# Attention and mixture-of-experts kernel on one core: the copy of the queries' high part moved behind the range shift on ScalarE

## The chip, the cores and the metric

One core of a Trainium2 chip runs the whole program. The metric is the device time of the run in microseconds (us). The engines are TensorE (PE, whose weight loads are shown apart as PEld), VectorE (DVE), ScalarE (ACT), GpSimd (POOL) and SyncE (SP, which issues most DMAs). Each takes its own instructions in the order in which they are written, and waits on semaphores for the others.

## The reference

`x` has the shape (4, 256, 128), and so has the context. Both are normalised over the last axis. The first layer is cross-attention with 16 heads of 64, whose queries come from `x` and whose keys and values come from the context followed by `x` (512 keys for each of 4 batches). The second layer is a mixture of 64 experts with 8 chosen per token, and a shared expert. Cut to what matters here:

```python
q = ln @ Wq ; k, v = split(concat([xn, ln]) @ Wkv)      # 16 heads of 64
sim = einsum('bhid,bhjd->bhij', q * 64**-0.5, k)         # 256 queries x 512 keys, per batch and head
attn = softmax(where(mask, sim, -max))
out = einsum('bhij,bhjd->bhid', attn, v) @ Wout          # then layer_norm, and + x
# experts: h = silu(x @ W_up[e]); y = h @ W_down[e]; sum over the 8 chosen e, weighted by sigmoid
```

## The kernel before

**Stages.** An opening loads weights and tokens, turns them, and makes the values. A loop over 32 steps makes the attention: step `i` is one pair of heads (`i // 4`) of one batch (`i % 4`). Then come the output's normalisation and the routing, and a loop over 32 tiles of experts. The change touches the 32 steps alone.

**One step.** A step has four score tiles of 128 queries x 512 keys (two heads x two halves of the queries). Numbers are kept in two parts, a high and a low one, so that three matmuls make one product (`three`, L712 to L714). The key projection is folded into the queries: `queries` multiplies the tokens by a matrix for each head and pair (`w_all`) and leaves 128 x 512 numbers in PSUM bank 7. A quarter of a pair's queries is made per step: two heads x two halves of the batches. ScalarE copies them to `q_hi` (L568, `q_high`), and VectorE subtracts this from PSUM to give `q_lo` (L1208, `q_low`). Both are read by the scores of a later step.

**Orders written by hand.** No scheduler moves anything. In step `i` the engines do this, in this order:

- TensorE: four score tiles (L712 to L714; tile t waits for the mask pass of the tile three before), `turn_last` (L837, transposes of the fourth probability tile of step i-1), `spread_inverse(i-2)` (L826, eight small matmuls that spread the inverse row sums over bank 7), `attend(i-2)` (L811, 24 matmuls), `project(i-3)` (L845), `queries` (L712 to L714 on `w_all`).
- VectorE: `normalise_out(i-3)` (L1194), the mask passes of tiles 0 and 1 (L1171, which also find the minimum), `q_low` (L1208), the mask passes of tiles 2 and 3, `take_inverse` (L1187, a copy of bank 7), `invert` (L1180), `last_low` (L1199).
- ScalarE: `q_high` (L568), `shift_range(i, 0)` (L554, makes the bias of tiles 0 and 1 from their minima), `exp` of tiles 0 and 1 (L546), `last_high` (L562), `shift_range(i, 2)`, `exp` of tiles 2 and 3.
- GpSimd: for the tiles 0 to 2 a cast of the probabilities to 16 bits (L391) and the rest that is left (L393). SyncE issues a DMA that transposes each (L321).

**Bank 7 ties these together.** The queries and the spread inverse use the same bank in turn. So `spread_inverse(i-2)` waits until `q_low` has read the queries that lie there:

```python
pe.wait_ge(s_rinv, i + 1)
pe.wait_ge(s_qlo, min(i + 5, STEPS))
```

With `i` as the argument of that call, that is the `q_low` of the step in which it stands. There are 28 steps, 2 to 29, in which `q_high` and `q_low` stand. The queries of step `i` come at the end of TensorE's step, ahead of the scores of step i+1, and are copied by ScalarE in step i+1.

Of the kernel before, what the change touches and what calls it, by code (L numbers as in the profile page):

```python
# [42 lines left out]
def xattn_moe(nc, x, ctx_in, mask, g_x, b_x, g_l, b_l, wq, wkv, wout, g_o, b_o,  # L43
# [9 lines left out]
    PAIRS = INNER // (2 * DH)  # L53
    SCALE = DH ** -0.5
    E, _, FF = w_up.shape
    FT = E * FF // P
    TILES = 2 * QT
# [4 lines left out]
    with stack:  # L62
# [400 lines left out]
        def _(act):  # L463
# [74 lines left out]
            def exp(i, t):  # L538
                act.wait_ge(s_bias, i * 2 + t // 2 + 1)
                if i and t < DMA_TILES:  # L540
                    act.wait_ge(s_plo, (i - 1) * DMA_TILES + t + 1)
                elif i:
                    act.wait_ge(s_lastT, i)
                if i >= 2 and t == 0:
                    act.wait_ge(s_rinv, i - 1)
                act.activation(prob[:, t, :], sc[:, t, :], ACT.Exp, bias=p_bias[:, t:t + 1],  # L546
                               scale=-1.0, accum_out=p_sum[:, i % 2, t:t + 1]).then_inc(s_exp, 1)

            def shift_range(i, t):

                act.wait_ge(s_masked, i * TILES + t + 2)
                if i:
                    act.wait_ge(s_exp, (i - 1) * TILES + t + 2)
                act.activation(p_bias[:, t:t + 2], neg_max[:, t:t + 2], ACT.Identity, bias=ln_range[:, 0:1])\  # L554
                    .then_inc(s_bias, 1)

            def last_high(i):

                act.wait_ge(s_lastT, i + 1)
                if i >= 2:  # L560
                    act.wait_ge(s_av, i - 1)
                act.activation(pT[:, i % 2, LAST_TILE // QT, 0:KT, LAST_TILE % QT, :],  # L562
                               ps[:, TURN_BANK, :].rearrange("p (j c) -> p j c", j=KT), ACT.Copy).then_inc(s_lastThi, 1)

            def q_high(c, quarter, bank=Q_BANK):
                act.wait_ge(s_q, c + 1)
                head, half = quarter % 2, quarter // 2
                act.activation(q_hi[:, head, half * 512:(half + 1) * 512], ps[:, bank, :],  # L568
                               ACT.Copy).then_inc(s_qhi, 1)
# [29 lines left out]
                act.activation(rs[:, cut], tmp[:, 0, cut], ACT.Sqrt).then_inc(s_std2, 1)  # L599

            for i in range(1, STEPS):
                if 2 <= i <= STEPS - B + 1:
                    q_high(i + 2, (i - 2) % B)
                shift_range(i, 0)
                exp(i, 0)
                exp(i, 1)
                last_high(i - 1)
                shift_range(i, 2)
                exp(i, 2)
                exp(i, 3)  # L610
# [817 lines left out]
```

## Time and profile before

| | |
|---|---|
| runs | 407.39, 408.2, 408.39 us |
| median | 408.2 us |
| profiled execution: its own time, and its span in the trace | 407.39 us, 405.6 us |
| TensorE / VectorE / ScalarE / GpSimd busy, share of the span | 89% / 73% / 66% / 63% |
| attention steps 3 to 29, each | 6.4 us |

Times in the rows are microseconds from the start of the span. The busy shares are means over stages with different limits. The attention steps fill the stretch from about 63 to 270 us.

### The profile page before, as it was taken

Reading aid. Unit: us, or ns where it says so; the run is one execution under the profiler, and the core shown is the slowest. Engines: PE = TensorE matmul, PEld = TensorE weight load, DVE = VectorE, ACT = ScalarE, POOL = GpSimd, SP = SyncE. Lnnn points to the kernel's source line nnn. Section 1 sums busy time; section 2 is a strip of 40 time slices with the busy share of each in tenths; the row PEclk is TensorE's granted clock in tenths of the full one; section 3 lists DMA queues with packets and bytes.
Section 4 is the critical chain, followed back from the end, with each engine's and each line's share of the span. In section 5 each row is a group of like instructions: output and inputs, shape, how many; then the busy total and the mean of one; then the engine's idle time right before and its main releaser. Section 6 shows DMA issues by size and latency. Waiting matters only on the chain.

```text
span 405.6 us, 7755 instructions
## 1 busy us (share of the span) xinstructions
PE 362.5 (89%) x2353; PEld 283.6 (70%) x2353; DVE 295.9 (73%) x700; ACT 267.3 (66%) x539; POOL 257.4 (63%) x347
## 2 busy tenths in 40 slices
PE   3578978999999999999999999732799999999996
PEld 2456755888888888888888888521566777777774
DVE  2788787786777768677686877538677777778895
ACT  3768886857768677686867767603586666666681
POOL 4214133869789788878878878723126777766691
PEclk9999999999999999999999999965599999999999
DMA  7300041797977999699696799940000000000001
GB/s 240 84 0 2 0 78 22 126 159 138 183 131 126 172 137 190 109 138 175 113 182 123 134 153 142 161 116 0 2 0 2 0 0 0 0 0 0 2 0 52
DMA packets 121123, 34.38 MB, mean 85 GB/s; under 512 B 110977, under 2 KB 120705, under 8 KB 121089
## 3 DMA queue, kind: packets, MB, share of 16 engines
q1 hardware_dynamic: 120656, 32.39, 45.7%
q10 hardware_dynamic: 432, 1.57, 1.2%
q8 instruction: 17, 0.28, 0.3%
q14 instruction: 18, 0.14, 0.1%
HBM read 8.26 MB, written 0.52 MB: 22 GB/s over the span
## 4 chain that ended last, share of the span: by engine, by line
PE 71%; ACT 8%; DVE 8%; DMA 6%; POOL 4%; issue 3%; SPq 0%; DVEq 0%; POOLq 0%; ACTq 0%
PE ps L712 15%; PE ps L714 15%; PE ps L713 15%; PE ps L811 8%; PE ps L845 4%; DMA pT<-p 4%; PE ps L826 4%; PE ps L953 4%; PE ps L837 3%; DMA tok<-in_ctx 2%; POOL p L393 2%; DVE v L1216 2%; ACT v L576 2%; POOL p L391 2%; ACT prob L546 1%
## 5 line engine op out<-in xcount | busy, mean ns | idle before, releaser
L393 POOL TENSOR_TENSOR p<-prob,p 128x512 f16<-128x512 f32 x96 | 111.8, 1165 | 7.7
L1171 DVE CUSTOM_DVE_ANT_0 sc<-ps,mask_add 128x512 f32<-128x512 f32 x128 | 85.7, 688 | 30.6 <-PE ps L714 29.7
L546 ACT ACTIVATE prob<-sc,p_bias 128x512 f32<-128x512 f32 x128 | 91.5, 716 | 4.1 <-POOL p L393 2.0
L391 POOL CAST p<-prob 128x512 f16<-128x512 f32 x96 | 58.6, 610 | 51.5 <-ACT prob L546 35.8
L554 ACT ACTIVATE p_bias<-neg_max,ln_range 128x2 f32<-128x2 f32 x64 | 18.5, 290 | 52.8 <-DVE neg_max L1171 52.8
L1368 DVE TENSOR_TENSOR h<-h,ps 128x1024 f32<-128x1024 f32 (+1 forms) x32 | 39.1, 1221 | 19.0 <-PE ps L953 17.8
L811 PE MATMUL ps<-pT,v 128*64 128x256 f16 x768 | 47.6, 273 | 3.8 <-issue 3.8
L712 PE MATMUL ps<-kv_hi,q_hi 128*128 128x512 f32 x128 | 50.5, 395 | 0.1
L714 PE MATMUL ps<-kv_hi,q_lo 128*128 128x512 f32 x128 | 50.2, 392 | 0.0
L713 PE MATMUL ps<-kv_lo,q_hi 128*128 128x512 f32 x128 | 50.0, 391 | 0.0
L811 PEld LDWEIGHTS ps<-pT,v 128*64 128x64 f16 x768 | 42.1, 110 | 4.3 <-issue 4.3
L666 ACT ACTIVATE h<-ps 128x1024 f32 (+1 forms) x32 | 32.8, 1027 | 16.7 <-PE ps L714 16.7
L418 POOL CAST wu_hi<-wup_s 128x128 fp32r (+1 forms) x30 | 25.8, 859 | 24.5 <-PE ps L714 24.2
L673 ACT ACTIVATE h_hi<-h 128x1024 fp32r (+1 forms) x26 | 27.6, 1062 | 13.1 <-PE ps L714 12.0
L1372 DVE TENSOR_TENSOR h_lo<-h,h_hi 128x1024 fp32r<-128x1024 f32 x26 | 31.8, 1224 | 0.0
L845 PE MATMUL ps<-ao,wo_s 128*128 128x256 f32 x64 | 23.4, 449 | 6.3 <-DVE ao L1194 6.3
L712 PE MATMUL ps<-xf_hi,wu_hi 128*128 128x512 f32 x60 | 28.5, 475 | 0.0
L712 PEld LDWEIGHTS ps<-kv_hi,q_hi 128*128 128x128 f32 x128 | 24.1, 188 | 5.9 <-DVE neg_max L1171 0.5
L713 PEld LDWEIGHTS ps<-kv_lo,q_hi 128*128 128x128 f32 x128 | 24.0, 188 | 5.3
L714 PEld LDWEIGHTS ps<-kv_hi,q_lo 128*128 128x128 f32 x128 | 24.0, 188 | 5.1
L1199 DVE TENSOR_TENSOR pT<-ps,pT 128x512 f16<-128x512 f32 x32 | 22.1, 690 | 7.3 <-ACT pT L562 7.3
L1216 DVE SCALAR_TENSOR_TENSOR v<-ps,range_v,v 128x512 f16<-128x512 f32 x32 | 22.7, 747 | 6.5 <-ACT v L576 6.4
(197 smaller groups left out, 785.0 us busy)
## 6 DMA issues: line engine op xcount, KB each, us to landing
wup_s<-in_L_ffn_W_up SPq DMA_DIRECT2D x8, 256.0 KB, 3.4
wdn_s<-in_L_ffn_W_down SPq DMA_DIRECT2D x8, 256.0 KB, 3.8
pT<-p SPq DMA_TRANSPOSE x96, 3.1
wkv_s<-in_L_xattn_Wkv ACTq DMA_DIRECT2D x2, 512.0 KB, 7.0
x_in<-in_x SPq DMA_DIRECT2D x2, 256.0 KB, 8.1
wq_s<-in_L_xattn_Wq ACTq DMA_DIRECT2D x1, 512.0 KB, 7.6
tok<-in_ctx SPq DMA_DIRECT2D x4, 128.0 KB, 8.1
wo_s<-in_L_xattn_Wout SPq DMA_DIRECT2D x1, 512.0 KB, 5.1
```

What stands on the lines that cost most here:

```text
L391: pool.tensor_copy(p16[:, t, 0, :], prob[:, t, :]).then_inc(s_phi, 1)
L393: pool.tensor_tensor(p16[:, t, 1, :], prob[:, t, :], p16[:, t, 0, :], ALU.subtract).then_inc(s_plo, 1)
L546: act.activation(prob[:, t, :], sc[:, t, :], ACT.Exp, bias=p_bias[:, t:t + 1], scale=-1.0, accum_out=p_sum[:, i % 2, t:t + 1]).then_inc(s_ ...
L666: act.activation(h_all[:, bass.ds(f * T, T)].rearrange("p (a c) -> p a c", a=2), ps[:, U_BANK + 2 * u:U_BANK + 2 * u + 2, :], ACT.Silu).th ...
L712: pe.matmul(o, a_hi, b_hi, start=start, stop=False, skip_group_check=skip)
L713: pe.matmul(o, a_hi, b_lo, start=False, stop=False, skip_group_check=skip)
L714: return pe.matmul(o, a_lo, b_hi, start=False, stop=stop, skip_group_check=skip)
L811: mm = pe.matmul(ps[cut, AV_BANK, 0:S], v16[:, b * KT + j, v, pair * P + head * DH:pair * P + (head + 1) * DH], pT[:, i % 2, head, p * KT ...
L845: pe.matmul(ps[:, OUT_BANK + at // 512, at % 512:at % 512 + S], wo_s[:, pair, :], ao[:, :], start=False, stop=False, skip_group_check=True ...
L1171: return dve.tensor_tensor_reduce(sc[:, t, :], ps[:, SCORE_BANK + (i * TILES + t) % SCORE_BANKS, :], mask_add[:, i % B, :], -SCALE, -LEAST ...
L1368: dve.tensor_tensor(hv, hv, ps[:, CW_BANK:CW_BANK + 2, :], ALU.mult).then_inc(s_h, 1)
L1372: dve.tensor_tensor(h_lo[:, u, :], h_all[:, bass.ds(f * T, T)], h_hi[:, u, :].bitcast(F32), ALU.subtract)\
```

## The change

In steps 2 to 29, `shift_range(i, 0)` is written ahead of `q_high` on ScalarE, and no longer behind it. Nothing is added or taken out, and no wait or buffer is changed.

```diff
             for i in range(1, STEPS):
+                shift_range(i, 0)
                 if 2 <= i <= STEPS - B + 1:
                     q_high(i + 2, (i - 2) % B)
-                shift_range(i, 0)
                 exp(i, 0)
                 exp(i, 1)
                 last_high(i - 1)
```

On ScalarE, at step 3, this stood there before (`prob` and `p_sum` are the results of `exp`, and the names in brackets are the semaphores that an instruction waits for):

```order
L546 ACTIVATE prob,p_sum<-sc,p_bias 128x512 [waits s_lastT,s_bias]
L568 ACTIVATE q_hi<-ps 128x512 [waits s_q]
L554 ACTIVATE p_bias<-neg_max,ln_range 128x2 [waits s_exp,s_masked]
L546 ACTIVATE prob,p_sum<-sc,p_bias 128x512 [waits s_rinv,s_plo,s_bias]
L546 ACTIVATE prob,p_sum<-sc,p_bias 128x512 [waits s_plo,s_bias]
L562 ACTIVATE pT<-ps 128x4x128 [waits s_av,s_lastT]
```

The copy to `q_hi` waits only for the queries' matmuls there. On the same engine, at the same place, in the changed kernel:

```order
L546 ACTIVATE prob,p_sum<-sc,p_bias 128x512 [waits s_lastT,s_bias]
L554 ACTIVATE p_bias<-neg_max,ln_range 128x2 [waits s_exp,s_masked]
L568 ACTIVATE q_hi<-ps 128x512 [waits s_q]
L546 ACTIVATE prob,p_sum<-sc,p_bias 128x512 [waits s_rinv,s_plo,s_bias]
L546 ACTIVATE prob,p_sum<-sc,p_bias 128x512 [waits s_plo,s_bias]
L562 ACTIVATE pT<-ps 128x4x128 [waits s_av,s_lastT]
```

The copy now stands behind an instruction that waits for the mask passes of tiles 0 and 1 (`s_masked`). The orders of TensorE and VectorE are the same in both kernels. On TensorE, at step 3, these rows stand in both, from the last score tile to the next step's queries:

```order
L712 MATMUL ps<-kv_hi,q_hi 128x512 [waits s_masked]
L713 MATMUL ps<-kv_lo,q_hi 128x512
L714 MATMUL ps<-kv_hi,q_lo 128x512
L837 MATMUL ps<-ident,prob 128x128 [waits s_lastTlo,s_exp]
L837 MATMUL ps<-ident,prob 128x128 x3
L826 MATMUL ps<-ident,p_rinv 64x128 [waits s_rbsb,s_qlo,s_rinv]
L826 MATMUL ps<-ident,p_rinv 64x128 x3
L811 MATMUL ps<-pT,v_78 64x256 [waits s_lastTlo,s_turned2,s_ao,s_turned1,s_turned0]
L811 MATMUL ps<-pT,v_78 64x256 x23
L845 MATMUL ps<-ao,wo_s 128x256 [waits s_ao]
L712 MATMUL ps<-kv_hi,w_all 128x512 [waits s_rbsb]
```

Nothing moved there. The first L826 row has the wait for `s_qlo`, and all rows below it stand behind that wait.

## Rows read from the trace of the kernel before

**Rows 1.** The page: busy time by engine, and the first line of the last-ended chain.
```profile
PE 362.5 (89%) x2353; PEld 283.6 (70%) x2353; DVE 295.9 (73%) x700; ACT 267.3 (66%) x539; POOL 257.4 (63%) x347
...
PE 71%; ACT 8%; DVE 8%; DMA 6%; POOL 4%; issue 3%; SPq 0%; DVEq 0%; POOLq 0%; ACTq 0%
```

**Rows 2.** Busy time by stretch: start:end, length, each engine's busy us, clock, DMA.
```profile
20.00:25.00 5.00, 3.75 (x15) 3.13 (x14) 4.62 (x20) 2.24 (x6) 0.00 (x0) 1.00 0.00 0
...
50.00:55.00 5.00, 2.32 (x9) 1.46 (x9) 3.05 (x6) 3.58 (x8) 3.62 (x5) 1.00 0.45 84
...
74.40:240.50 166.10, 165.92 (x1377) 137.77 (x1376) 123.27 (x338) 119.12 (x312) 135.90 (x157) 1.00 0.86 147
```

**Rows 3.** Timeline of one step: start, length, engine, line, operation, [idle before, releaser].
```profile
157.13 0.60 ACT L568 ACTIVATE q_hi<-ps 128x512 fp32r<-128x512 f32 x1
...
157.99 0.69 DVE L1171 CUSTOM_DVE_ANT_0 sc<-ps,mask_add 128x512 f32<-128x512 f32 x1 [1.03 <-PE ps L714]
...
159.28 0.69 DVE L1208 TENSOR_TENSOR q_lo<-ps,q_hi 128x512 fp32r<-128x512 f32 x1
159.40 0.29 ACT L554 ACTIVATE p_bias<-neg_max,ln_range 128x2 f32<-128x2 f32 x1 [1.68 <-DVE neg_max L1171]
...
159.73 0.72 ACT L546 ACTIVATE prob<-sc,p_bias 128x512 f32<-128x512 f32 x1
...
160.18 0.41 PEld L826 LDWEIGHTS ps<-ident,p_rinv 128*64 128x64 f32 x8 [0.17 <-issue]
...
161.76 0.69 DVE L1199 TENSOR_TENSOR pT<-ps,pT 128x512 f16<-128x512 f32 x1 [0.15 <-ACT pT L562]
```

**Rows 4.** Groups by line over the whole span: count | busy, mean ns | idle before.
```profile
L568 ACT ACTIVATE q_hi<-ps 128x512 fp32r<-128x512 f32 x32 | 19.0, 595 | 0.9
L554 ACT ACTIVATE p_bias<-neg_max,ln_range 128x2 f32<-128x2 f32 x64 | 18.5, 290 | 52.8 <-DVE neg_max L1171 52.8
```

**Rows 5.** Timeline of the step at 164 us, whose mask pass came late.
```profile
166.05 0.69 DVE L1208 TENSOR_TENSOR q_lo<-ps,q_hi 128x512 fp32r<-128x512 f32 x1
...
166.81 0.45 PEld L826 LDWEIGHTS ps<-ident,p_rinv 128*64 128x64 f32 x8 [0.39 <-issue]
```

**Rows 6.** Timeline of step 2, the first step with a copy to q_hi.
```profile
69.57 0.57 ACT L568 ACTIVATE q_hi<-ps 128x512 fp32r<-128x512 f32 x1
69.78 0.08 DVE L1171 DVE_READ_ACCUMULATOR2_ANT neg_max<- 128x1 f32 x1
...
70.05 0.28 ACT L554 ACTIVATE p_bias<-neg_max,ln_range 128x2 f32<-128x2 f32 x1
...
70.18 0.69 DVE L1208 TENSOR_TENSOR q_lo<-ps,q_hi 128x512 fp32r<-128x512 f32 x1 [0.32 <-ACT q_hi L568]
...
70.98 0.45 PEld L826 LDWEIGHTS ps<-ident,p_rinv 128*64 128x64 f32 x8 [0.52 <-issue]
```

**Rows 7.** Timeline of ScalarE in the opening: a shift, and an unrelated copy behind it.
```profile
51.95 0.30 ACT L554 ACTIVATE p_bias<-neg_max,ln_range 128x2 f32<-128x2 f32 x1 [1.42 <-DVE neg_max L1171]
52.15 1.25 ACT L576 ACTIVATE v<-ps,range_v 128x512 f16<-128x512 f32 x2
```

**Rows 8.** Timeline of TensorE's weight loads: L826 in steps 3 and 29.
```profile
77.02 0.41 PEld L826 LDWEIGHTS ps<-ident,p_rinv 128*64 128x64 f32 x8 [0.17 <-issue]
...
243.61 0.41 PEld L826 LDWEIGHTS ps<-ident,p_rinv 128*64 128x64 f32 x8 [0.17 <-issue]
```

**Rows 9.** Timeline of the last steps: exp and GpSimd of step 29, later GpSimd waits, last attend.
```profile
240.36 0.61 POOL L391 CAST p<-prob 128x512 f16<-128x512 f32 x1 [0.89 <-DMA pT<-p]
...
243.16 0.72 ACT L546 ACTIVATE prob<-sc,p_bias 128x512 f32<-128x512 f32 x1
...
244.04 0.61 POOL L391 CAST p<-prob 128x512 f16<-128x512 f32 x1
...
249.88 0.61 POOL L391 CAST p<-prob 128x512 f16<-128x512 f32 x1 [0.39 <-DMA pT<-p]
...
252.59 0.61 POOL L391 CAST p<-prob 128x512 f16<-128x512 f32 x1 [0.85 <-DMA pT<-p]
...
266.18 1.67 PE L811 MATMUL ps<-pT,v 128*64 128x256 f16 x24 [3.79 <-issue]
```

## The prediction, made before the changed kernel was run

> **What bounds the kernel now.** I read the busy shares first [rows 1]. TensorE leads with 89%, and the chain that ended last lies on it for 71% of the span. Then I read the stretch of the attention steps in the view of busy time by stretch [rows 2]. From 74.4 to 240.5 us TensorE is busy 165.92 of 166.10 us, at the full granted clock. The other engines have room there: ScalarE is busy 119.12 us and VectorE 123.27. So a step costs what TensorE's queue costs. From step 3 to step 29 the same instruction returns after (243.61 - 77.02) / 26 = 6.41 us [rows 8]. Any time that TensorE must wait inside a step is added to that step. The question is whether the move on ScalarE makes TensorE wait.
>
> Next comes the timeline of one step [rows 3]. The copy to q_hi runs at 157.13, while ScalarE would idle anyway: behind it, the engine still waits 1.68 us for the minima of tiles 0 and 1. The shift runs at 159.40. VectorE starts q_lo at 159.28, right behind its second mask pass, because q_hi is long there. It ends at 159.97. TensorE's next user of that bank, L826, starts at 160.18. That is close. The code makes L826 wait for this very q_lo, and in the step where q_lo ended late, at 166.74, L826 started at 166.81 with 0.39 us idle before it and not the usual 0.17 [rows 5]. So the wait binds 0.07 us after q_lo's end, and in a normal step q_lo has only 160.18 - 159.97 - 0.07 = 0.14 us to spare.
>
> **What the move does to the copy.** Nothing is added, so there is only the new order to cost. The copy can now start only behind the shift, which itself waits for the mask pass of tile 1. The copy loses its place in idle time. Its own wait, for the queries' matmuls, is met long before. The new chain in a step, counted from the start of the shift:
>
> - Shift to copy: 0.20 us. In the opening, a copy that doesn't need the shift's result starts 52.15 - 51.95 = 0.20 after it [rows 7]. The other bound is 0.33, the distance of an exp that does need it (159.73 - 159.40) [rows 3]. The copy doesn't read the bias, so I take 0.20.
> - The copy: 0.60 us [rows 3, 4]. Directly behind other work it took 0.57 [rows 6].
> - Copy's end to q_lo: 70.18 - (69.57 + 0.57) = 0.04 us, in the one step where q_lo did wait for it [rows 6].
> - q_lo: 0.69 us [rows 3].
> - Its end to L826: 0.07 us [rows 5]; in step 2 it was 70.98 - 70.87 = 0.11 [rows 6].
>
> The sum is 0.20 + 0.60 + 0.04 + 0.69 + 0.07 = 1.60 us from the shift to L826. Before, it was 160.18 - 159.40 = 0.78 [rows 3]. TensorE therefore waits **0.82 us more in each such step**. By the bounds of the terms it is 0.79 (0.57 for the copy) to 0.99 (0.33 and 0.11). The mask pass that starts this chain depends on scores that TensorE makes before the wait, so nothing in the step starts earlier to repay it. Everything behind L826 on TensorE (attend, project, queries, the next step's scores) is late by the same 0.82, and so is the next step's shift. The loss is paid again in each step.
>
> Steps 3 to 29 have this form, 27 of them. Step 2 differs: there the copy ran just before the shift and q_lo already waited for it [rows 6]. The minima of tile 1 were read by 69.86. The shift then starts at about 69.90, and L826 at 69.90 + 1.60 = 71.50 in place of 70.98, so 0.52 more.
>
> **What else moves.** VectorE's queue has four passes behind q_lo. Tiles 2 and 3 are masked about 1 us later. The scores that wait for these masks are the second and third of the next step, over 3 us away. The spread inverse is taken from bank 7 after them, and the queries that wait for it are late themselves. The subtraction in L1199, which starts at 161.76 now, comes some 0.9 us later. VectorE idles 1.03 us ahead of a step's first mask pass, so it costs nothing [rows 3]. On ScalarE the first exp now follows the copy. It starts at 0.20 + 0.60 - 0.09 = 0.71 after the shift (instructions in a row overlap by 0.09: in step 2 the shift starts at 70.05 and the copy ends at 70.14 [rows 6]) and not 0.33 after it, so 0.38 later. ScalarE's idle 1.68 us ahead of the shift takes that [rows 3]. GpSimd needs three times 1.8 us, 5.4 of a step that grows to 7.2, so it gains room. These are covered. If VectorE's cover were gone, the price would be the 0.9 us of a late L1199 per step, which the next step's masks would pass on.
>
> **The tail of the attention.** The last attend waits 3.79 us for the transposed probabilities, which come from GpSimd and DMA, not from TensorE [rows 9]. So a part of TensorE's loss could be hidden there. I follow it from step 29. The scores of step 29 are late by step 2 and 26 further steps: 0.52 + 26 x 0.82 = 21.8 us. Its first exp is 0.38 later still: 22.2. Before, that exp ended at 243.88, and GpSimd took it at 244.04. The same distance, 0.16, lies between an exp and a GpSimd that waited for it, so GpSimd had no backlog there. From 244.04 to 266.18 it was the pace of GpSimd and DMA, and steps 30 and 31 have no copy. I take that stretch as unchanged. So the loss at the last attend is 22.2, and TensorE's own loss, 22.7, stays inside its 3.79 us of idle. The three DMA waits of GpSimd in the tail (0.89, 0.39 and 0.85) may go or grow by a microsecond: low end -2.1, high end +1.0. What follows the attention is moved as a whole.
>
> **The sum.** 407.39 us of the profiled execution + 22.2 = 429.6. The median of the runs is 0.8 us above that execution, so on it the sum gives **430.4 us**, 5.4% slower.
>
> **Rivals.**
>
> *The delay stays under cover, and the time is the same.* The mechanism: ScalarE idles 52.8 us in sum ahead of the shifts, and the 28 moved copies are 28 x 0.60 = 16.8 us, so they might only use other idle time of a lightly loaded engine. Its place is the wait of L826, and it decides if q_lo ends no more than 0.14 us later than now. Price: 0, so 408.2 us. The Trainium skill, page "Perfetto Trace Analysis", section "Identifying the Most-Contended Engine", says to find the engine with the highest occupancy and to optimize that one first. Read so, ScalarE with 66% is not what counts, and its order shouldn't either; the rows on L826 differ from that. Against this rival speaks that q_lo's own chain of 0.60 + 0.04 + 0.69 us now starts no sooner than the second minimum, which moves q_lo's end by 0.82 + 0.14 = 0.96 us, not 0.14. I give it 4%.
>
> *Each step loses more, 0.99 us.* ScalarE might hold the copy back as it holds an exp (0.33), with the longer release of TensorE (0.11). Then the scores of step 29 are late by 0.7 + 26 x 0.99 = 26.4, the tail by 26.8, and the time is 435.0. The copy does not depend on the shift, which speaks against it: 14%.
>
> *The tail gives some back.* With a longer step the DMA has more time for each transpose, and GpSimd enters its last steps without waits. With 2.1 us less: 428.3. For it speaks that the waits are on DMA; against it, that steps 30 and 31 themselves keep their old pace: 12%.
>
> *ScalarE's earlier shift gains.* In step 2 alone the shift starts 0.15 us sooner (69.90, not 70.05). If all of the kernel were like step 2 with an unhindered TensorE, 28 x 0.15 = 4.2 us would be won: 404.0. In the other 27 steps the copy is over long before the minima come, and the shift waits for them [rows 3], so nothing can start sooner: 1%.
>
> *The clock falls.* TensorE would idle 1.0 us of 7.2. In stretches where it was busy only 3.75 or 2.32 of 5 us, the granted clock stayed at 1.00, which is 2.4 GHz [rows 2]. At half of it a step's 6.2 us would cost about as much again, some 170 us more. I give it 1%.
>
> **How the numbers follow.** The forecast, 0.79 to 0.87 us in each step and an unchanged tail, has 68%. It covers 429.5 to 431.8 us. The range for 8 in 10 takes in the tail's low end together with the cheapest copy (19.3 us more on 407.39: 426.7) and the dearest step (435.0). I set 426.0 to 435.5. What a measurement can tell from no change is about 0.3%. Slower by more than that: 95%. Within it: 4%. Faster: 1%.
>
> **What would show it.** In the profile of the changed kernel, L826 should have about 1.0 us idle before it in 28 steps, released by q_lo. The copy should start 0.20 us behind the shift. q_lo should have an idle stretch before it of about 1 us, and L826 should return after 7.2 us. The shifts of tiles 0 and 1 should keep about 1.7 us of idle ahead of them, less the later exps. The last attend's wait should stay near 3.3 us. The prediction is wrong if the period of steps 3 to 29 stays at 6.4 us, or if another idle stretch on TensorE, at attend or at the scores, appears beside L826.

## The result: 429.7 us, 21.4 us slower, and the profile after

| | before | after |
|---|---|---|
| median of 4 runs each on one chip, us | 408.29 (407.39 to 408.54) | 429.71 (426.49 to 430.13) |
| profiled execution: its own time / span, us | 407.39 / 405.6 | 430.14 / 428.3 |
| attention steps 3 to 29, each | 6.41 | 7.24 |

The changed kernel takes 1.0517 times as long (95% interval 1.0469 to 1.0566). The forecast was 430.4 us.

The page after, busy time by engine and the first line of the chain that ended last, answers to [rows 1]:

```profile
PE 365.3 (85%) x2353; PEld 285.3 (67%) x2353; DVE 295.5 (69%) x700; ACT 264.6 (62%) x539; POOL 257.6 (60%) x347
...
PE 72%; DVE 7%; issue 7%; ACT 7%; DMA 4%; POOL 2%; SPq 0%; DVEq 0%; POOLq 0%; ACTq 0%
```

The counts are the same and the busy times nearly so (ScalarE 2.7 us less, TensorE 2.8 more). The span is 22.7 us longer, and nearly all of that length is idle time on every engine. The chain gained "issue", 7% and no longer 3%: time in which an engine waited for nothing that the profile names. The view of busy time by stretch, after, with the columns of [rows 2], shows where:

```profile
77.00:260.00 183.00, 163.00 (x1339) 134.34 (x1339) 119.20 (x329) 114.06 (x306) 131.84 (x152) 1.00 0.71 132
```

TensorE idles 20.0 us of these 183. Before, it idled 0.2 of 166. The granted clock is still 1.00. The groups by line say ahead of which instruction (count | busy, mean ns | idle just before; [rows 4] before):

```profile
L1208 DVE TENSOR_TENSOR q_lo<-ps,q_hi 128x512 fp32r<-128x512 f32 x32 | 22.1, 690 | 23.7 <-ACT q_hi L568 23.7
...
L826 PE MATMUL ps<-ident,p_rinv 128*64 128x128 f32 x256 | 21.0, 282 | 21.6 <-issue 20.8 <-DVE q_lo L1208 0.8
...
L554 ACT ACTIVATE p_bias<-neg_max,ln_range 128x2 f32<-128x2 f32 x64 | 18.9, 296 | 82.5 <-DVE neg_max L1171 80.1
L568 ACT ACTIVATE q_hi<-ps 128x512 fp32r<-128x512 f32 x32 | 18.6, 580 | 0.0
L826 PEld LDWEIGHTS ps<-ident,p_rinv 128*64 128x64 f32 x256 | 14.1, 135 | 28.3 <-issue 28.3
```

Read from the bottom: TensorE's weight loads (PEld) idled 28.3 us ahead of L826, and 6.1 in the trace of before. Its matmuls (PE) idled 21.6 us there, and 0.5 before: a gap of 0.17 us between two groups of loads lies under matmuls that the trace shows as still running. The forecast had `q_lo` as the releaser; the profile names it for 0.8 of the 21.6 us and puts the rest down to "issue", so that the wait is for `q_lo` is shown by the distances below and by the experiments, and not by this label. VectorE idled 23.7 us ahead of `q_lo`, all of it until the copy to `q_hi`. The copy itself waited for nothing (0.0): it stood in its queue behind the shift. The 22.2 us that L826 gained are nearly the whole of the 22.7. One step in the timeline of after, against [rows 3]:

```profile
163.48 0.08 DVE L1171 DVE_READ_ACCUMULATOR2_ANT neg_max<- 128x1 f32 x1
163.59 0.30 ACT L554 ACTIVATE p_bias<-neg_max,ln_range 128x2 f32<-128x2 f32 x1 [2.62 <-DVE neg_max L1171]
...
163.80 0.58 ACT L568 ACTIVATE q_hi<-ps 128x512 fp32r<-128x512 f32 x1
...
164.27 0.71 ACT L546 ACTIVATE prob<-sc,p_bias 128x512 f32<-128x512 f32 x1
164.41 0.69 DVE L1208 TENSOR_TENSOR q_lo<-ps,q_hi 128x512 fp32r<-128x512 f32 x1 [0.85 <-ACT q_hi L568]
...
165.17 0.45 PEld L826 LDWEIGHTS ps<-ident,p_rinv 128*64 128x64 f32 x8 [0.96 <-issue]
...
166.65 0.66 DVE L1199 TENSOR_TENSOR pT<-ps,pT 128x512 f16<-128x512 f32 x1
```

Shift, copy, `q_lo`, L826 now stand nose to tail: 163.59, 163.80, 164.41, 165.17. That is 1.58 us from the shift to L826, where it was 0.78. Meanwhile VectorE idles 0.85 us ahead of `q_lo`, for the copy, and TensorE's loads idle 0.96 us ahead of L826, where it was 0.17. In step 2 ([rows 6]) the copy lost its place too:

```profile
69.90 0.08 DVE L1171 DVE_READ_ACCUMULATOR2_ANT neg_max<- 128x1 f32 x1
...
70.02 0.30 ACT L554 ACTIVATE p_bias<-neg_max,ln_range 128x2 f32<-128x2 f32 x1 [0.24 <-DVE neg_max L1171]
...
71.64 0.23 PEld L826 LDWEIGHTS ps<-ident,p_rinv 128*64 128x64 f32 x4 [1.04 <-issue]
```

From the end of the minimum's read to L826 it is 71.64 - 69.98 = 1.66 us, and was 70.98 - 69.86 = 1.12. The weight loads of L826 in steps 3 and 29 ([rows 8]) give the period: (266.77 - 78.43) / 26 = 7.24 us, so 0.84 more in each step.

```profile
78.43 0.45 PEld L826 LDWEIGHTS ps<-ident,p_rinv 128*64 128x64 f32 x8 [0.96 <-issue]
...
266.77 0.45 PEld L826 LDWEIGHTS ps<-ident,p_rinv 128*64 128x64 f32 x8 [0.96 <-issue]
```

The timeline of the last steps answers to [rows 9]:

```profile
265.87 0.71 ACT L546 ACTIVATE prob<-sc,p_bias 128x512 f32<-128x512 f32 x1
...
266.74 0.61 POOL L391 CAST p<-prob 128x512 f16<-128x512 f32 x1 [1.76 <-ACT prob L546]
...
272.95 0.61 POOL L391 CAST p<-prob 128x512 f16<-128x512 f32 x1 [0.75 <-ACT prob L546]
...
275.35 0.61 POOL L391 CAST p<-prob 128x512 f16<-128x512 f32 x1 [0.55 <-DMA pT<-p]
...
282.54 0.61 POOL L391 CAST p<-prob 128x512 f16<-128x512 f32 x1
...
288.09 1.28 PE L811 MATMUL ps<-pT,v 128*64 128x256 f16 x10 [2.72 <-issue]
```

The exp of step 29 is late by 265.87 - 243.16 = 22.7 us, GpSimd's cast by the same, and its last cast by 282.54 - 259.76 = 22.8. So GpSimd gave nothing back, though its waits for DMA in this stretch fell from 2.13 to 0.55 us in sum: a wait for the exp (0.75) stood in for one of them. Behind GpSimd's last instruction, the last attend came 288.09 - 284.39 = 3.70 us later and no longer 266.18 - 261.61 = 4.57. So the attend is late by 21.9. Why its last transposes landed sooner, no run shows.

### The profile page after: what moved, and what is told of

Its sections match the earlier page's. It is cut to its first block, busy times and chain, and to the rows that moved or that the text cites. A ratio compares the mean times of both kernels' runs of the same rounds, so it can differ in the third digit from the quotient of the medians.

```text
span 428.3 us, 7755 instructions
## 1 busy us (share of the span) xinstructions
PE 365.3 (85%) x2353; PEld 285.3 (67%) x2353; DVE 295.5 (69%) x700; ACT 264.6 (62%) x539; POOL 257.6 (60%) x347
## 4 chain that ended last, share of the span: by engine, by line
PE 72%; DVE 7%; issue 7%; ACT 7%; DMA 4%; POOL 2%; SPq 0%; DVEq 0%; POOLq 0%; ACTq 0%
PE ps L712 16%; PE ps L714 15%; PE ps L713 15%; PE ps L811 9%; PE ps L845 4%; PE ps L826 4%; PE ps L953 3%; PE ps L837 3%; DMA tok<-in_ctx 2%; DMA pT<-p 2%; DVE v L1216 2%; ACT v L576 2%; POOL p L391 1%; POOL p L393 1%; ACT sel L622 1%
## 5 line engine op out<-in xcount | busy, mean ns | idle before, releaser
L811 PE MATMUL ps<-pT,v 128*64 128x256 f16 x768 | 49.5, 277 | 2.7 <-issue 2.7
L811 PEld LDWEIGHTS ps<-pT,v 128*64 128x64 f16 x768 | 44.0, 112 | 3.0 <-issue 2.9
L826 PE MATMUL ps<-ident,p_rinv 128*64 128x128 f32 x256 | 21.0, 282 | 21.6 <-issue 20.8
L1208 DVE TENSOR_TENSOR q_lo<-ps,q_hi 128x512 fp32r<-128x512 f32 x32 | 22.1, 690 | 23.7 <-ACT q_hi L568 23.7
L826 PEld LDWEIGHTS ps<-ident,p_rinv 128*64 128x64 f32 x256 | 14.1, 135 | 28.3 <-issue 28.3
```

The lines of the kernel that those rows point to most:

```text
L811: mm = pe.matmul(ps[cut, AV_BANK, 0:S], v16[:, b * KT + j, v, pair * P + head * DH:pair * P + (head + 1) * DH], pT[:, i % 2, head, p * KT ...
L826: mm = pe.matmul(ps[head * DH:(head + 1) * DH, Q_BANK, qt * P:(qt + 1) * P], p_rinv[:, i % 2, t:t + 1].broadcast_to([P, DH]), ident[:, :], ...
```

## The experiments

The theory: TensorE's L826 waits for `q_lo`, `q_lo` for the copy, and the copy now stands behind the shift. The first rival: any delay of ScalarE's or VectorE's work costs time, since exps, masks and GpSimd are late as well, and L826 is only where it shows. The second: the lost time is not the chain's length but a dearer start of TensorE after a stall. All times are medians with the range of the runs. The period is the mean distance of L826 from step 3 to step 29 (with a bank of its own, the same count of steps at the place where the spread then stands). The ratio is against runs of the kernel before on the same chip; on the three chips used, its medians were 408.67, 409.33 and 408.6 us.

**A bank of its own for the spread inverse.** Both orders of ScalarE were built with the spread moved out of bank 7, so that it needs no `q_lo`. The same edit went into the changed kernel and the kernel before:

```diff
-                if i:
-                    pe.wait_ge(s_ao, i)
+                pe.wait_ge(s_rbsb, i + 1)
                 terms = [(j, v, p) for v, p in ((0, 0), (0, 1), (1, 0)) for j in range(KT)]
...
             def spread_inverse(i):
                 pe.wait_ge(s_rinv, i + 1)
-                pe.wait_ge(s_qlo, min(i + 5, STEPS))
                 if i:
-                    pe.wait_ge(s_rbsb, i)
+                    pe.wait_ge(s_ao, i)
...
-                        mm = pe.matmul(ps[head * DH:(head + 1) * DH, Q_BANK, qt * P:(qt + 1) * P],
+                        mm = pe.matmul(ps[head * DH:(head + 1) * DH, AV_BANK, qt * P:(qt + 1) * P],
...
                         score_step(i, t)
+                        if t == 0 and i >= 2:
+                            spread_inverse(i - 2)
...
                 if i >= 2:
-                    spread_inverse(i - 2)
+                    if i >= STEPS:
+                        spread_inverse(i - 2)
                     attend(i - 2)
...
-                    if i == 1:
-                        pe.wait_ge(s_qlo, B)
-                    else:
-                        pe.wait_ge(s_rbsb, i - 1)
+                    pe.wait_ge(s_qlo, i + 3)
                     queries((i + 3) // B, (i - 1) % B)
...
                 mask_scores(i, 0)
+                if i >= 2:
+                    take_inverse(i - 2)
                 mask_scores(i, 1)
...
-                if i >= 2:
-                    take_inverse(i - 2)
                 invert(i - 1)
```

The spread now stands behind the first score tile, the attend waits for the copy of it that `take_inverse` makes, and the queries, not the spread, wait for `q_lo`.

> The changed kernel, with the spread inverse taken out of bank 7: it goes into bank 6 (the attend's own), stands behind the first score tile on TensorE, and is copied out by VectorE behind its first mask pass. So the spread inverse no longer waits for q_lo; the queries do, at the end of the step. ScalarE's order is that of the changed kernel, and q_lo ends just as late. My theory (the loss is TensorE's wait for q_lo ahead of the spread inverse): steps fall back from 7.24 to 6.4 us and the time to 408 us, give or take 2. Rival (the loss comes from the later exps, or from VectorE's later passes behind q_lo): steps stay near 7.2 us and the time near 430 us.

> The same bank change on the kernel before (ScalarE copies q_hi ahead of the shift). It is the control for e1, and may be of use by itself. My theory: q_lo was 0.14 us early for TensorE, so nothing is won by freeing it: 408 us, and no more than 1 us from e1. Rival: the 0.17 us that TensorE idles before L826 in each step of the kernel before are a wait for q_lo or for the bank's reader, and they go: 28 x 0.17 = 4.8 us less, 403.5 us.

| | us | ratio to before | period |
|---|---|---|---|
| after's order, own bank | 414.82 (413.69 to 416.14) | 1.0139 [1.0082, 1.0197] | 6.75 |
| before's order, own bank | 416.81 (416.04 to 417.96) | 1.0202 [1.0143, 1.0261] | 6.74 |

In this layout the order on ScalarE makes no difference to the steps: their periods are equal to 0.01 us, and the profiled spans are 414.3 and 414.7 us. I had expected the medians within 1 us of each other; they are 2.0 apart, with the changed order the faster, and where that comes from is not shown. Still, `q_lo` is as late as in the changed kernel. The timeline of after's order with its own bank:

```profile
162.34 0.42 PEld L824 LDWEIGHTS ps<-ident,p_rinv 128*64 128x64 f32 x8 [0.36 <-issue]
...
162.93 0.19 PEld L712 LDWEIGHTS ps<-kv_hi,q_hi 128*128 128x128 f32 x1 [0.17 <-issue]
...
165.65 1.23 PEld L810 LDWEIGHTS ps<-pT,v 128*64 128x64 f16 x24 [0.17 <-issue]
...
165.67 0.69 DVE L1206 TENSOR_TENSOR q_lo<-ps,q_hi 128x512 fp32r<-128x512 f32 x1 [0.85 <-ACT q_hi L568]
```

`q_lo` waits 0.85 us for the copy here too, and nobody on TensorE waits for `q_lo`. That settles the first rival for steps of this length: the lateness of the copy, of `q_lo` and of the exps costs nothing once L826 needs no `q_lo`. The expected 408 us was missed by both kernels alike, as the layout itself costs 0.34 us in each step. The rows show idle time of 0.36, 0.17 and 0.17 us ahead of TensorE's loads, at places where 64-column work meets 128-column work, and 0.20 us behind the attend as before: 0.90 us in four places. The kernel before has two such places, of 0.17 and 0.20. Of the 0.53 us more, about 0.2 come back behind the gaps: the loads of `project` follow those of the attend after 1.43 us and not 1.51, and the second load of the next score tile follows the first after 0.11 us and not 0.23.

**A dose: the copy still later, behind the first exp.** Against the changed kernel:

```diff
                 shift_range(i, 0)
+                exp(i, 0)
                 if 2 <= i <= STEPS - B + 1:
                     q_high(i + 2, (i - 2) % B)
-                exp(i, 0)
```

> The copy to q_hi one place further: behind the first exp of the step. The first exp is then as early as in the kernel before, and q_lo is later than in the changed one by exp and start, 0.33 + 0.72 - 0.20 = 0.85 us. My theory: each step costs another 0.85 us (8.09 us), 27 to 28 of them, so 429.7 + 23 = 453 us (449 to 456). Rival (the later first exp makes the loss): 408 us.

It took 453.63 us (451.86 to 454.62), ratio 1.1084 [1.1018, 1.1149], with a period of 8.08. The timeline:

```profile
166.72 0.30 ACT L554 ACTIVATE p_bias<-neg_max,ln_range 128x2 f32<-128x2 f32 x1 [2.62 <-DVE neg_max L1171]
...
167.05 0.72 ACT L546 ACTIVATE prob<-sc,p_bias 128x512 f32<-128x512 f32 x1
...
167.77 0.58 ACT L568 ACTIVATE q_hi<-ps 128x512 fp32r<-128x512 f32 x1
...
168.38 0.69 DVE L1208 TENSOR_TENSOR q_lo<-ps,q_hi 128x512 fp32r<-128x512 f32 x1 [1.70 <-ACT q_hi L568]
...
169.14 0.45 PEld L826 LDWEIGHTS ps<-ident,p_rinv 128*64 128x64 f32 x8 [1.81 <-issue]
```

The copy starts 1.05 us behind the shift and not 0.21, and the period grows by the same 0.84 once more. Here the first exp stands where it stood before, 0.33 behind the shift, and the kernel is 45 us slower. So the later first exp is not the cause. That the price is linear in the copy's delay speaks against the second rival, except for a few hundredths (below).

**Half of the dose: the changed order from step 16 on.**

```diff
+                late = i >= 16
-                if 2 <= i <= STEPS - B + 1:
+                if not late and 2 <= i <= STEPS - B + 1:
                     q_high(i + 2, (i - 2) % B)
                 shift_range(i, 0)
+                if late and 2 <= i <= STEPS - B + 1:
+                    q_high(i + 2, (i - 2) % B)
```

> The copy is behind the shift only in steps 16 to 29; steps 2 to 15 have the old order. My theory (each late step adds 0.84 us on its own): half of the loss, 14 steps x 0.84 less 0.8 given back in the tail = 11 us, 419.3 us (418 to 421). Steps 3 to 15 take 6.41 us, 17 to 29 take 7.24 us. Rival (a loss of the tail of the attention, or of a lag that builds up): the whole 21.4 us, or nearly nothing.

It took 418.20 us (417.07 to 420.34), ratio 1.0234 [1.0166, 1.0301]. The period is 6.40 us from step 3 to step 15 and 7.25 from step 16 to step 29. The loss starts at the first step with the changed order and is paid once in each:

```profile
153.64 0.41 PEld L829 LDWEIGHTS ps<-ident,p_rinv 128*64 128x64 f32 x8 [0.17 <-issue]
...
160.82 0.44 PEld L829 LDWEIGHTS ps<-ident,p_rinv 128*64 128x64 f32 x8 [0.97 <-issue]
```

**`q_lo` late without ScalarE.** ScalarE has the order of before. On VectorE, `q_low` stands one mask pass later:

```diff
+                mask_scores(i, 2)
                 if 2 <= i <= STEPS - B + 1:
                     q_low(i + 2, (i - 2) % B)
-                mask_scores(i, 2)
```

> ScalarE as in the kernel before. VectorE makes q_lo one pass later, behind the mask pass of tile 2. So q_lo ends about 0.61 us later (the distance of two passes in a row) with nothing changed on ScalarE. My theory (only q_lo's end counts, whoever makes it late): each step costs 0.61 - 0.14 + 0.04 = 0.5 us more, 28 steps 14 us, 422.5 us (420 to 425). Rival (the loss has to do with ScalarE's order): 408.5 us, or less since tile 2 is masked earlier.

It took 423.09 us (419.68 to 425.86), ratio 1.0319 [1.0247, 1.0391], period 6.99. So a late `q_lo` alone makes TensorE wait, with the copy and the shift in their old places:

```profile
160.91 0.30 ACT L554 ACTIVATE p_bias<-neg_max,ln_range 128x2 f32<-128x2 f32 x1 [1.70 <-DVE neg_max L1171]
...
161.47 0.69 DVE L1208 TENSOR_TENSOR q_lo<-ps,q_hi 128x512 fp32r<-128x512 f32 x1
...
162.22 0.45 PEld L826 LDWEIGHTS ps<-ident,p_rinv 128*64 128x64 f32 x8 [0.71 <-issue]
```

`q_lo` started 0.12 us ahead of the shift in the kernel before and 161.47 - 160.91 = 0.56 behind it here. That is 0.68 later, of which 0.14 was to spare: 0.54. Measured were 0.71 - 0.17 = 0.54 us more idle time, and 0.58 more in the period (for the rest, see the loss in each step, below).

**`q_lo` early.** The opposite: `q_low` ahead of the second mask pass, which makes the shift and the exps later. Is the 0.17 us that L826 idles in the kernel before a wait for `q_lo`?

```diff
-                mask_scores(i, 1)
                 if 2 <= i <= STEPS - B + 1:
                     q_low(i + 2, (i - 2) % B)
+                mask_scores(i, 1)
```

> The kernel before, with q_lo one pass earlier on VectorE (ahead of the mask pass of tile 1), so q_lo ends 0.6 us sooner and the second mask, the shift and the exps 0.6 us later. My theory: TensorE's 0.17 us of idle time ahead of L826 aren't a wait for q_lo, and the later exps are covered: 6.41 us a step, 408.5 us (408 to 409.5, since the last step's exps come no later). Rivals: the gap closes, 404 us; or the later shift costs something by itself, which would also be a part of the change's loss: 412 us or more.

It took 408.78 us (407.7 to 410.15, 10 runs), ratio 1.0008 [0.9984, 1.0033], period 6.40. `q_lo` ended 0.9 us ahead of L826 and the gap stayed, so it is not a wait for `q_lo`:

```profile
160.82 0.69 DVE L1208 TENSOR_TENSOR q_lo<-ps,q_hi 128x512 fp32r<-128x512 f32 x1
...
162.15 0.30 ACT L554 ACTIVATE p_bias<-neg_max,ln_range 128x2 f32<-128x2 f32 x1 [1.84 <-DVE neg_max L1171]
162.39 0.42 PEld L826 LDWEIGHTS ps<-ident,p_rinv 128*64 128x64 f32 x8 [0.17 <-issue]
```

The shift stands 0.24 us ahead of L826 and no longer 0.78. So it also shows that a shift and exps that are 0.54 us later cost nothing as such, in steps of 6.40 us.

**Other work ahead of the wait.** If TensorE must wait for `q_lo`, `project(i-3)`, which needs nothing of it, can stand in the gap. The edit went into both kernels:

```diff
+                if i >= 3:
+                    project(i - 3)
                 if i >= 2:
                     spread_inverse(i - 2)
                     attend(i - 2)
-                if i >= 3:
-                    project(i - 3)
```

> The changed kernel, with project(i-3) moved ahead of the spread inverse on TensorE, so that its 0.63 us lie in the stretch in which TensorE waits for q_lo. My theory (the loss is an idle stretch of 0.8 us more in front of the spread inverse, with nothing else tied to it): 0.63 of the 0.84 us per step come back; 6.61 us a step, 429.7 - 17 = 412.5 us (411 to 415). Rival (the later shift chain as a whole sets the step): 7.24 us and 430 us as before.

> The same move of project on the kernel before, the control for e10. q_lo gets 0.77 us to spare and not 0.14, but nothing waited for it. My theory: 6.41 us a step and 408.5 us, no change. Rival (part of the 0.17 us of idle time ahead of L826 was a wait for q_lo): up to 4.8 us less, 404 us.

| | us | ratio to before | period | idle ahead of L826 |
|---|---|---|---|---|
| changed order | 418.37 (415.93 to 420.08) | 1.0261 [1.0198, 1.0323] | 6.81 | 0.69 |
| order of before | 406.35 (405.05 to 408.24, 10 runs) | 0.9955 [0.9925, 0.9984] | 6.40 | 0.33 |

The timeline of the changed order with `project` first:

```profile
159.39 0.30 PEld L845 LDWEIGHTS ps<-ao,wo_s 128*128 128x128 f32 x2
160.38 0.44 PEld L826 LDWEIGHTS ps<-ident,p_rinv 128*64 128x64 f32 x8 [0.69 <-issue]
...
162.31 0.19 PEld L712 LDWEIGHTS ps<-kv_hi,w_all 128*128 128x128 f32 x1 [0.20 <-issue]
```

Half of the loss goes: 0.43 of 0.84 us in each step. I had expected 0.63, the time that the chain of the kernel before puts down to `project`. But the 0.20 us gap behind the attend does not go with it and now stands before the queries. What goes is the 0.32 us from the loads of `project` to those of the queries, and 0.11 in the queries themselves, whose second load now follows the first after 0.11 us and not 0.22. The order of before with `project` first has the lowest median of this study, 0.2 to 0.8% below the kernel before. I had expected no change. Its steps keep their period and its profiled span, 405.6 us, equals that of before, so where its two microseconds come from is not shown.

**A wide spread.** If the 0.17 us gaps come from the change of width, the spread could be made with 128 columns: two matmuls in place of four, on an inverse that the reciprocal writes 64 times over. The trace has two rows for each of these matmuls, which is why its counts are 4 and 8.

```diff
-            ("p_rinv", [P, 2, TILES], F32),
+            ("p_rinv", [P, 2, QT, 2 * DH], F32),
...
-                    for head in range(2):
-                        t = head * QT + qt
-                        mm = pe.matmul(ps[head * DH:(head + 1) * DH, Q_BANK, qt * P:(qt + 1) * P],
-                                       p_rinv[:, i % 2, t:t + 1].broadcast_to([P, DH]), ident[:, :],
+                    mm = pe.matmul(ps[:, Q_BANK, qt * P:(qt + 1) * P],
+                                   p_rinv[:, i % 2, qt, :], ident[:, :],
...
-                dve.reciprocal(p_rinv[:, i % 2, :], p_sum[:, i % 2, :]).then_inc(s_rinv, 1)
+                dve.reciprocal(p_rinv[:, i % 2, :, :].rearrange("p q (h d) -> p h q d", h=2),
+                               p_sum[:, i % 2, :].rearrange("p (h q) -> p h q", h=2).unsqueeze(3)
+                               .broadcast_to([P, 2, QT, DH])).then_inc(s_rinv, 1)
```

> The kernel before, with the spread inverse made by 2 matmuls over all 128 columns of the array (from reciprocals that VectorE writes out 64 times, 128x256 in place of 128x4) in place of 4 matmuls over 64 columns each. My reading of e1 and e2 is that TensorE idles 0.17 to 0.36 us wherever 128-column and 64-column work meet; here that gap moves from before the spread inverse to before the attend, and the spread inverse halves from 0.59 to 0.30. L826 then wants to start 0.17 us earlier, which q_lo allows but for 0.03. So 0.25 us less in each of 31 steps: 6.15 us a step, 400.7 us (399 to 404). Rival (the gap belongs to the waits and not to the column width; or GpSimd and its DMAs can't follow a step of 6.15 us): 408 us or 404.

> Both: the wide spread inverse in bank 6, behind the first score tile, with ScalarE's order of the kernel before. All of it then has 128 columns where it stands, so the two gaps of e2 (0.36 and 0.17 us) go, and the spread inverse halves. Theory: 6.745 - 0.53 + 0.17 (the attend's gap is there already, so no more of it: 6.745 - 0.53 - 0.29 = 5.93 at best); 6.0 us a step and 397 us (394 to 402). Rival (the gaps come from waits or from the switch of banks): 6.45 us a step, 408 us. Second rival: GpSimd's loop through the DMA, over 6 us, becomes the bound: 403 us.

> The same wide spread inverse on the changed kernel. My theory: TensorE still waits until q_lo is done, 1.59 us behind the shift, so only what stands behind that wait gets shorter: 0.30 less for the spread inverse, and 0.17 more for the gap that now stands behind it. So 7.24 - 0.13 = 7.11 us a step and 429.7 - 4 = 426 us, and the distance to e7 grows to 25 us: the faster TensorE gets, the more q_lo's late end costs. Rival (a fixed price of 0.84 us in each step): 21 us from e7, 422 us.

| | us | ratio to before | period |
|---|---|---|---|
| order of before, wide | 408.38 (405.27 to 409.11, 10 runs) | 0.9966 [0.9930, 1.0002] | 6.45 |
| order of before, wide, own bank | 419.38 (418.7 to 421.23) | 1.0270 [1.0209, 1.0332] | 6.80 |
| changed order, wide | 434.38 (431.02 to 435.24) | 1.0597 [1.0523, 1.0670] | 7.38 |

The gain of 8 us that I expected of the first did not come. Its timeline:

```profile
160.27 0.59 PEld L835 LDWEIGHTS ps<-ident,prob 128*128 128x128 f32 x4
...
160.89 0.52 PEld L824 LDWEIGHTS ps<-ident,p_rinv 128*128 128x128 f32 x4
...
161.53 1.01 PEld L811 LDWEIGHTS ps<-pT,v 128*64 128x64 f16 x20
```

The gap ahead of the spread is gone (160.89 - 160.86 = 0.03 us), but four wide loads take 0.52 us where eight narrow ones took 0.41. The narrow ones overlap: at a mean of 135 ns, eight of them would fill 1.08 us one behind the other, and four wide ones at 190 ns 0.76. So halving their number saves nothing. From the end of the transposes' loads to the attend it is 161.53 - 160.86 = 0.67 us, and was 0.17 + 0.38 = 0.55 with the gap. The attend gives 0.08 of that back (`project` follows it after 1.43 us and not 1.51), and the period is 0.04 longer. The second is inconclusive on gaps. The wide reciprocal holds up VectorE, and TensorE then waits for another result of it:

```profile
164.69 0.52 PEld L822 LDWEIGHTS ps<-ident,p_rinv 128*128 128x128 f32 x4 [0.57 <-issue]
164.72 0.68 PE L822 MATMUL ps<-ident,p_rinv 128*128 128x128 f32 x4 [0.17 <-DVE ao L1192]
```

The third misses its absolute time with the first, but not the distance: 26.0 us between the two orders with the wide spread, against 21.4 with the narrow one, and 7.38 - 6.45 = 0.93 us in each step, against 0.84. The price is not fixed: L826 is ready 0.14 us sooner, and `q_lo` is not.

**The tail's wait.** The last attend waits 3.79 us in the kernel before. The last load of experts' weights (L309 and L312) is issued behind the transposes of step 30, ahead of those of step 31. It was put behind the small loads that follow:

```diff
-                    load_experts(i // B)
+                    if i // B < PAIRS - 1:
+                        load_experts(i // B)
...
+            load_experts(PAIRS - 1)
```

> The kernel before, with the last of the eight loads of expert weights (512 KB, issued in step 30 between the transposes) put behind the last small loads, after the attention. It is a try for a version that beats both. In the kernel before the last attend waits 3.79 us for transposes that share the DMA engines with that load. Theory: they land 1 to 2 us sooner, 406.5 us. Rival: the transposes are no faster, or the experts' first weights now come late at 278 us: 408.5 us or 411.

It took 408.53 us (406.91 to 410.29, 10 runs), ratio 1.0005 [0.9984, 1.0026]: no gain. The wait is the same 3.79 us, so that load isn't what holds the last transposes back. The load of 512 KB (L334) that is issued directly behind them in both kernels was not moved, so it may still be that. The last attend in the timeline:

```profile
268.00 2.71 PE L813 MATMUL ps<-pT,v 128*64 128x256 f16 x24 [3.79 <-issue]
```

## Why the prediction was right, and where it was off

- **The chain in a step** was the right one. Forecast 0.20 + 0.60 + 0.04 + 0.69 + 0.07 = 1.60; measured 0.21 + 0.58 + 0.03 + 0.69 + 0.07 = 1.58. Three experiments carry it: without the wait of L826 the order is free, with the copy later by another exp the price doubles, and a late `q_lo` with an unchanged ScalarE costs time by itself.
- **The loss in each step**, forecast 0.82, was 0.84. In an ordinary step it is 7.23 - 6.40 = 0.83, and the chain gives 0.79 to 0.80 of it (idle ahead of L826 from 0.17 to 0.96). The other 0.03 was not in the sum: behind the stall, the attend's 24 loads take 1.35 us and not 1.32. L826's loads take 0.45 and not 0.41, but the attend starts 0.38 us behind L826 in both kernels, so that is not passed on. The same was seen with the late `q_lo`. One step costs more than the rest. In it VectorE starts the mask pass of tile 1 late, by 0.35 us before and 0.34 after ([rows 5]; why is not shown). Before, that step took 6.63 us, 0.23 more than the others, since `q_lo` had 0.14 to spare. In the changed kernel nothing is to spare, and it takes 179.99 - 172.41 = 7.58, the full 0.35 more:

```profile
172.41 0.45 PEld L826 LDWEIGHTS ps<-ident,p_rinv 128*64 128x64 f32 x8 [0.96 <-issue]
...
179.99 0.44 PEld L826 LDWEIGHTS ps<-ident,p_rinv 128*64 128x64 f32 x8 [1.32 <-issue]
```

- **Step 2**: forecast 0.52, measured 0.54.
- **What else moves** stayed covered, as said. The exps are 0.68 us behind the shift and no longer 0.33: 0.35 later (forecast 0.38). L1199 is 3.06 us behind the shift and no longer 2.36, so 0.70 later (forecast 0.9, too high). The early `q_lo` shows that such delays are free.
- **The idle time ahead of the shift** was the step that missed. I said 1.7 us less the later exps, so about 1.3; it is 2.62, against 1.68 in [rows 3]. I had left out that the copy (0.60) no longer stands in it, and that the step is 0.84 longer while the exps are only 0.35 later: 1.68 + 0.60 + 0.84 - 0.35 = 2.77, near the 2.62. It carries no term of the sum.
- **The last attend**: forecast 22.2 us later, measured 21.9. This holds two misses that offset each other. The exp of step 29 was 22.7 later and not 22.2 (about 0.4 from steps that cost more than 0.82, and 0.1 that the trace was later by before step 2). The tail then gave 0.8 back, in the flight of the last transposes. The rival that named GpSimd's waits for DMA was wrong on the mechanism: they shrank, and its last cast moved by the full 22.8. The last attend's wait was 2.72 us, not 3.3.
- **The total**: on the profiled execution the sum gave 429.6 us and 430.14 was measured, 0.5 more. The median was put 0.8 above that execution and came out 0.4 below it, 1.2 less than thought. So 429.71 against 430.4 holds two misses of opposite sign, and that much of its closeness is luck.
- **What follows the attention** was not moved quite as a whole. From the last attend to the end of the span it is 140.2 us and was 139.4. The attend itself is 1.1 us longer. The view of busy time by stretch, after:

```profile
286.00:288.00 2.00, 0.00 (x0) 0.00 (x0) 0.00 (x0) 0.00 (x0) 0.00 (x0) 0.93 1.00 221
288.00:290.00 2.00, 1.91 (x19) 1.91 (x21) 0.00 (x0) 0.00 (x0) 0.00 (x0) 0.50 0.92 271
```

  It ran at a granted clock of 0.50 (1.2 GHz), behind an idle stretch of 2.72 us in which the clock fell, and took 2.77 us. Before it took 1.67 us, behind a longer idle stretch (3.79 us), at a mean of 0.84 in its own:

```profile
266.00:268.00 2.00, 1.82 (x25) 1.49 (x26) 0.00 (x0) 0.00 (x0) 0.00 (x0) 0.84 0.83 247
```

  Only 0.4 of the 1.1 us are left at ScalarE's next instruction, which starts 295.73 - 288.09 = 7.64 us behind the attend and started 273.45 - 266.18 = 7.27 behind it before. The other 0.4 of the 0.8 arises from 28 to 42 us behind the attend, where the mean granted clock is 0.92 and was 0.98. The new order need not be the cause: in the kernel whose last load was put back, with the steps of before, the same attend took 2.71 us.

- **The clock in the steps** stayed at 1.00 with 0.96 us of idle in each 7.24.
- **Occupancy** alone was a poor guide here, as the timeline had said. The Trainium skill, page "Perfetto Trace Analysis", section "Identifying the Most-Contended Engine", starts from the engine with the highest occupancy, which is TensorE here. The first rival read into that that an order on ScalarE, busy 66%, would not matter; these runs disagree with that reading, by 5.2%. The next section of the same page, "Optimization Strategy", has the reader look for gaps on the chosen engine and for the semaphore behind each, and the 28.3 us ahead of L826 are found that way.

## What to carry to other kernels

A free slot on a lightly loaded engine is not as good as any other: ask who waits for the moved instruction's result, and who waits for that one, until the engine that bounds the kernel is reached, and compare the delay with what is to spare at that last wait (0.14 us here, of a copy that moved from 2.27 us ahead of the shift to 0.21 behind it). Where the bound engine waits in the end, work that needs an early result should not be put behind work that needs a late one. Where it doesn't wait, as with the spread in a bank of its own, the order is free. If the wait can't be avoided, independent work of the bound engine can stand ahead of it; here it took back 0.43 of 0.84 us, its own length and not the gap beside it.

## What the runs showed of the hardware that I had not expected

- TensorE's weight loads idle 0.17 to 0.36 us at most places where 128-column work meets 64-column work. An early `q_lo` left 0.17 in place, the wide spread took it away, and a spread between two score tiles brought 0.36 and 0.17. With `project` ahead of the spread the gap there was 0.33 us, and the gap behind the attend moved to the queries. That the width is the cause fits all of these rows, but only the wide spread tests it.
- Eight 64-column loads, two for each matmul, take less time (0.41 us) than the four 128-column ones that make the same 128x256 numbers (0.52).
- The reciprocal on 128x256 took 1743 ns, and on 128x4 168 ns. In the groups of the wide spread and of the kernel before:

```profile
L1178 DVE RECIPROCAL p_rinv<-p_sum 128x256 f32<-128x256 f32 x32 | 55.8, 1743 | 0.0
```

```profile
L1180 DVE RECIPROCAL p_rinv<-p_sum 128x4 f32<-128x4 f32 x32 | 5.4, 168 | 0.0
```

- Behind stalls of 0.39 us ([rows 5]) to 1.81 us, L826's loads took 0.44 to 0.45 us and not 0.41, and the attend's 1.35 and not 1.32, at an unchanged granted clock. Behind gaps of 0.17 and 0.33 us they did not.
